# Target attention on eight cores: exponentials in place in PSUM, another order for the last two groups, the last four pairs in halves, all eight GpSimd pairs without a break

## The chip, the cores and the metric

The kernel runs on 8 cores of one Trainium2 chip, each with its own eighth of the users and with no exchange between cores. The metric is the device time of the slowest core in microseconds. Before the change it is 194.84 us, the median of 3 runs (194.68 to 196.11).

## The reference

For each of 1024 users there are 200 keys of 128 numbers, a query and a mask. An MLP gives each key a score, a masked softmax makes weights of the scores, and the output is the weighted sum of the keys:

```python
att_in = jnp.concatenate([qe, keys, qe - keys, qe * keys], axis=-1)   # 512 wide
h = jax.nn.relu(att_in @ W1 + b1)                                     # 256 wide
h = jax.nn.relu(h @ W2 + b2)                                          # 128 wide
scores = (h @ W3 + b3)[..., 0]
scores = jnp.where(mask_bool, scores, jnp.float32(-10000.0))
probs = jax.nn.softmax(scores, axis=-1) * mask_bool.astype(scores.dtype)
denom = probs.sum(axis=-1, keepdims=True)
probs = jnp.where(denom > 0, probs / jnp.maximum(denom, 1e-12), jnp.zeros_like(probs))
user_interest = jnp.einsum('bn,bnd->bd', probs, keys)
```

## The kernel before

A core has 128 users, worked in 64 pairs (0 to 63) of two users, that is of 400 keys. The keys lie transposed in SBUF (128 features by 400 keys), and all of them stay there. The pairs form nine groups: seven of eight pairs (groups 0 to 6), then group 7 (pairs 56 to 59) and group 8 (pairs 60 to 63).

For a pair, DVE makes the layer 1 weights of both users (`weights`, L541). PE runs layer 1 (L721: four fp32 matmuls of 200 columns in two passes each) into `layer1_ps`, ACT evicts it with bias and relu (`hidden_layer1`, L444) and rounds it to a high part (`high1`, L453), DVE subtracts for a low part (`low1`, L558), PE runs layer 2 as six matmuls of the parts (L743), and ACT evicts that (`hidden_layer2`, L459; DVE for the first 16 pairs, L567). The last two pairs, 62 and 63, aren't split: layer 2 runs there as whole fp32 matmuls. For a group, PE scores its pairs into one row per pair of one PSUM bank (`score`, L759: fp32 matmuls that spread the rows over four quadrants of 32 partitions), DVE overwrites masked scores (`hide_masked`, L583) and finds the maxima (`find_top`, L589), ACT makes the exponentials into an SBUF tile (`exponentials`, L477), DVE multiplies them by the mask and sums them (`sums`, L599), bounds the sum (`bound_sums`, L607) and inverts it (`invert`, L613).

The weights of the keys stand on single partitions then and must reach all 128. For groups 0 to 6 SP writes the rows to DRAM (`kept_dram`, four transfers, L353) and reads them back broadcast (`spread`, four transfers of two pairs, L364). For groups 7 and 8 PE spreads them by matmuls with a row of ones (`spread_by_pe`, L781) into banks that are free by then, and the inverses of group 8 by four more (L790). DVE multiplies keys and weights and sums them, once for each user of a pair (`pool_keys`, L625). Of group 6 the pairs 49 to 55 are taken from it: GpSimd multiplies (`products`, L406; four of them after the inverse of group 7, three after that of group 8) and ACT sums (`sum_products`, L467). `normalise` (L640) multiplies a group's results by the inverses, and SP stores the last results (L395).

The order on each engine is written out by step: in step t, DVE makes the weights of pair t, PE runs layer 1 of pair t - 2 and layer 2 of pair t - 5, ACT evicts layer 1 of pair t - 2, and so on; the LAG constants say how many steps after a group's last pair its score and what follows are due. Within a step PE takes layer 1, layer 2 and then a score that is due. Pooling takes one pair per step, from step last + 13 of its group on (last + 12 for group 5). Groups 5 and 6 are hurried by one step, and group 7 has steps of its own. After the steps each engine has its list for the end. Engines wait by semaphores with constants; layer 1 of a pair waits for the eviction of the pair two before, a low part for its high part, layer 2 for the low part, and a score for the evictions of all its pairs.

## Time and profile before

| what | us |
|---|---|
| median of 3 runs | 194.84 |
| profiled execution, its own time | 196.0 |
| span of its slowest core (5), first to last instruction | 193.7 |
| span of the fastest core (1) | 189.1 |
| granted TensorE clock, mean, core 5 | 0.994 |

The rows below are of the profiled execution; what holds in them for core 5 is meant when no core is named. PE is TensorE's matmuls and PEld its weight loads, DVE is VectorE, ACT is ScalarE, POOL is GpSimd, SP issues the transfers. In a timeline a row has its start in us from the span's start, its duration, the engine, the line and operation, and in brackets the idle time before it with what ended it; an "x8" has that many instructions merged.

### The profile page before, as it was taken

Reading aid. Unit: us, or ns where it says so; the run is one execution under the profiler, and the core shown is the slowest. Engines: PE = TensorE matmul, PEld = TensorE weight load, DVE = VectorE, ACT = ScalarE, POOL = GpSimd, SP = SyncE. Lnnn points to the kernel's source line nnn. Section 1 sums busy time; section 2 is a strip of 40 time slices with the busy share of each in tenths; the row PEclk is TensorE's granted clock in tenths of the full one; section 3 lists DMA queues with packets and bytes.
Section 4 is the critical chain, followed back from the end, with each engine's and each line's share of the span. In section 5 each row is a group of like instructions: output and inputs, shape, how many; then the busy total and the mean of one; then the engine's idle time right before and its main releaser. Section 6 shows DMA issues by size and latency. Waiting matters only on the chain.

```text
span 193.7 us, 3687 instructions; the slowest of 8 cores (189.1 to 193.7 us)
## 1 busy us (share of the span) xinstructions
PE 183.5 (95%) x1077; PEld 168.5 (87%) x1077; DVE 175.3 (90%) x536; ACT 170.7 (88%) x433; POOL 7.8 (4%) x12
## 2 busy tenths in 40 slices
PE   7399999999999999999999999999999999999970
PEld 7398999979998899979997999979998999798430
DVE  0358999998999999999999999999999999988695
ACT  3049999968999799999999999999999999999585
POOL 2000000000000000000000000000000000000173
PEclk9999999999999999999999999999999999999997
DMA  6779999999083007600460029200750084004900
GB/s 136 171 221 303 343 344 333 323 338 325 40 197 149 0 3 107 242 0 1 76 268 3 2 17 237 98 0 3 135 208 5 3 179 165 0 0 31 323 2 3
DMA packets 7891, 25.84 MB, mean 133 GB/s; under 512 B 1480, under 2 KB 2240, under 8 KB 7872
## 3 DMA queue, kind: packets, MB, share of 16 engines
q1 hardware_dynamic: 7728, 25.41, 44.1%
q10 hardware_dynamic: 144, 0.20, 0.6%
q8 instruction: 8, 0.13, 0.3%
q14 instruction: 11, 0.09, 0.2%
HBM read 25.46 MB, written 0.16 MB: 132 GB/s over the span
## 4 chain that ended last, share of the span: by engine, by line
PE 88%; DMA 4%; POOL 3%; ACT 1%; DVE 1%; issue 1%; POOLq 0%; ACTq 0%; DVEq 0%
PE layer_ps L721 46%; PE layer_ps L743 35%; PE score_ps L759 6%; DMA first_sb<-first 4%; POOL spread L406 3%; PE layer_ps L707 1%; ACT hidden L444 1%; DVE spread L625 1%; POOLq L150 0%; ACT spread L467 0%; DVE kept L599 0%; ACT exps L477 0%; DVE pooled L640 0%; DVE kept L613 0%; ACTq L150 0%
## 5 line engine op out<-in xcount | busy, mean ns | idle before, releaser
L444 ACT ACTIVATE hidden<-layer_ps,biases 128x200 f32<-128x200 f32 x256 | 94.7, 526 | 8.1 <-PE layer_ps L721 7.8
L721 PE MATMUL layer_ps<-keys,user_weights 128*128 128x200 f32 x512 | 99.6, 339 | 0.2 <-ACT hidden L444 0.2
L721 PEld LDWEIGHTS layer_ps<-keys,user_weights 128*128 128x128 f32 x512 | 90.1, 193 | 5.1 <-issue 4.4
L558 DVE TENSOR_TENSOR hidden_low<-hidden,hidden_high 128x800 fp32r<-128x800 f32 x62 | 61.3, 988 | 1.9 <-ACT hidden_high L453 1.6
L453 ACT CAST hidden_high<-hidden 128x800 fp32r<-128x800 f32 x61 | 59.8, 980 | 0.6
L541 DVE SCALAR_TENSOR_TENSOR user_weights<-first_sb,key_weights 128x256 f32<-128x256 f32 x128 | 56.0, 480 | 0.0
L743 PE MATMUL layer_ps<-hidden_high,w_high 128*128 128x400 f32 x124 | 51.5, 415 | 0.0
L743 PE MATMUL layer_ps<-hidden_low,w_high 128*128 128x400 f32 x124 | 42.8, 345 | 0.0
L743 PE MATMUL layer_ps<-hidden_high,w_low 128*128 128x400 f32 x124 | 42.7, 344 | 0.0
L459 ACT ACTIVATE hidden<-layer_ps,second_sb 128x400 f32<-128x400 f32 x48 | 35.6, 742 | 1.5 <-PE layer_ps L743 1.5
L625 DVE SCALAR_TENSOR_TENSOR spread<-keys,spread 128x200 f32<-128x200 f32 x98 | 31.7, 363 | 0.0
L743 PEld LDWEIGHTS layer_ps<-hidden_high,w_high 128*128 128x128 f32 x124 | 23.4, 189 | 0.7 <-issue 0.7
L743 PEld LDWEIGHTS layer_ps<-hidden_high,w_low 128*128 128x128 f32 x124 | 23.5, 189 | 0.0
L743 PEld LDWEIGHTS layer_ps<-hidden_low,w_high 128*128 128x128 f32 x124 | 23.3, 188 | 0.0
L406 POOL TENSOR_TENSOR spread<-spread,keys 128x400 f32<-128x400 f32 x7 | 6.5, 953 | 182.4 <-DVE spread L625 181.4
L759 PE MATMUL score_ps<-hidden,w_window 128*32 128x400 f32 x128 | 12.6, 506 | 0.0
L567 DVE TENSOR_SCALAR hidden<-layer_ps,second_sb 128x400 f32<-128x400 f32 x16 | 10.1, 632 | 1.2 <-PE layer_ps L743 0.8
L625 DVE DVE_READ_ACCUMULATOR spread<-keys,spread 128x1 f32 x98 | 8.2, 84 | 0.0
L759 PEld LDWEIGHTS score_ps<-hidden,w_window 128*32 128x32 f32 x128 | 3.2, 109 | 5.6 <-issue 5.6
L477 ACT ACTIVATE exps<-score_ps,minus_top 128x200 f32<-128x200 f32 x18 | 7.7, 448 | 0.0
L599 DVE SCALAR_TENSOR_TENSOR kept<-mask_int,exps 128x200 f32<-128x200 int32 x18 | 6.2, 375 | 1.6 <-ACT exps L477 1.6
L431 ACT ACTIVATE biases<-layer_ps,second_sb 128x128 f32<-128x128 f32 x2 | 0.6, 366 | 7.5 <-PE layer_ps L707 7.5
(45 smaller groups left out, 69.4 us busy)
## 6 DMA issues: line engine op xcount, KB each, us to landing
keys<-keys_t SPq DMA_DIRECT2D x15, 800.0 KB, 20.8
spread<-kept_dram SPq DMA_DIRECT2D x28, 402.0 KB, 6.0
keys<-keys_t SPq DMA_DIRECT2D x3, 200.0 KB, 8.9
first_sb<-first SPq DMA_DIRECT2D x1, 576.0 KB, 7.2
mask_int<-mask SPq DMA_DIRECT2D x28, 3.1 KB
kept_dram<-kept SPq DMA_DIRECT2D x28, 3.1 KB
keys<-keys_t ACTq DMA_DIRECT2D x1, 200.0 KB, 7.3
second_sb<-second SPq DMA_DIRECT2D x1, 129.5 KB, 7.7
```

Source lines behind the costliest of these rows:

```text
L406: nc.gpsimd.tensor_tensor(spread_of(pair), spread_of(pair), keys[:, pair], ALU.mult).then_inc(products_done, 1)
L444: last = nc.scalar.activation(hidden1[:, b, h, users(s)], layer1_ps[:, ps, h, users(s)], ACT.Relu, bias=biases[:, h, user:user + 1])
L453: nc.scalar.copy(hidden1_high[:, b], hidden1[:, pair % HIDDEN1_BUFS]).then_inc(high1_by_act, 1)
L459: nc.scalar.activation(hidden2[:, pair % HIDDEN2_BUFS], layer2_ps[:, pair % LAYER2_BUFS, 0:W], ACT.Relu, bias=b2_sb[:, 0:1]).then_inc(hidd ...
L477: nc.scalar.activation(exps[:, g % EXPS_BUFS, s], score_ps[:, g % SCORE_BUFS, users(s)], ACT.Exp, bias=minus_top[:, g % 2, s:s + 1], accum ...
L541: last = nc.vector.scalar_tensor_tensor(out=user_weights[:, b, s], in0=w1_prod, scalar=queries[:, user:user + 1], in1=key_weights[:], op0= ...
L558: nc.vector.tensor_tensor(hidden1_low[:, b], hidden1[:, pair % HIDDEN1_BUFS], hidden1_high[:, b].bitcast(F32), ALU.subtract).then_inc(low1 ...
L567: nc.vector.tensor_scalar(hidden2[:, b], layer2_ps[:, pair % LAYER2_BUFS, 0:W], b2_sb[:, 0:1], 0.0, ALU.add, ALU.max).then_inc(hidden2_by_ ...
L625: last = nc.vector.scalar_tensor_tensor(out=weights_of_keys[:, users(s)], in0=keys[:, pair, users(s)], scalar=1.0, in1=weights_of_keys[:, ...
L721: last = nc.tensor.matmul(layer1_ps[:, ps, h, users(s)], user_weights[:, b, s, h * P:(h + 1) * P], keys[:, pair, users(s)], start=True, st ...
L743: last = nc.tensor.matmul(layer2_ps[:, ps, 0:W], w[:, h], x[:, h], start=(n == 0), stop=(n == len(parts) - 1))
L759: last = nc.tensor.matmul(score_ps[QUADRANT * q:QUADRANT * (q + 1), g % SCORE_BUFS, 0:W], w3_window[:, MOST_ROWS - 1 - row:MOST_ROWS - 1 - ...
```

## The change

- Exponentials are written over the scores in their PSUM bank, and their sums into two further columns of it; DVE reads both there. PSUM is one tile of eight banks, `banks`, of which the old names are parts. A score now waits for the sums and the bound of the group two before, and `sums` of groups 0 to 7 for both halves of the exponentials.
- Pooling begins at last + 12 for all groups. Group 5 is no longer hurried, groups 6 and 7 are: score at last + 6 and ahead of that step's layer 2, masks and maxima at last + 6, exponentials and sums at last + 7. At steps 63 and 64 ACT evicts layer 2 ahead of layer 1.
- Masks and kept rows move in transfers of four rows (one for each quadrant), two for a group of eight, where there were four of two rows.
- The weights of group 7 are spread ahead of the last pair's layer 2. That layer 2, its eviction, and of group 8 the scores, masks, maxima, exponentials and spreads are done in two halves (a user of each pair each). The four matmuls for the last inverses go, since the second half's spread carries them. DVE pools all of group 7 ahead of the last masks.
- GpSimd multiplies eight pairs (48 to 55), one after another, as soon as low part 62 in number and the pooling of pair 47 are done; ACT sums one of them before the last evictions, two before and five after the last exponentials.
- Four instead of nine idle matmuls of 512 columns keep PE busy before the last spreads.

```diff
-LAG_POOL = 13
-
-HURRIED_LAG = {LAG_HIDE: 7, LAG_EXPS: 8, LAG_SUMS: 8, LAG_POOL: 12}
+LAG_POOL = 12
+
+
+LAG_SCORE_HURRIED = 6
+LAG_HIDE_HURRIED = 6
+LAG_EXPS_HURRIED = 7
+LAG_SUMS_HURRIED = 7
...
-POOLED_BY_ACT = 7
+POOLED_IN_TWOS = ()
+
+
+POOLED_BY_ACT = 8
+SUMMED_BEFORE_LAST_EVICTION = 1
 SUMMED_BETWEEN = 2
-MADE_BEFORE = 4
+EVICTED_FIRST_AT = (63, 64)
+FIRST_WHOLE = 62
+PRODUCTS_AFTER_LOW = 62
+POOLED_BEFORE_SCORES = 4
...
-WARM_SPREAD = 9
+WARM_SPREAD = 4
...
+    HURRIED = range(FIRST_BY_PE + 1 - HURRIED_GROUPS, FIRST_BY_PE + 1)
...
+    HURRIED_SCORE_STEP = {g: GROUP_LAST[g] + LAG_SCORE_HURRIED for g in HURRIED}
...
+        banks = psum("banks", [P, 8, 512])
+        layer1_ps = banks[:, 0:4].rearrange("p (b h) n -> p b h n", h=HALVES)
+        layer2_ps = banks[:, 4:6]
+        score_ps = banks[:, 6:8]
...
+        late_halves = banks[:, 4:8]
...
+            return score_ps[:, s if g == N_GROUPS - 1 else g % SCORE_BUFS]
...
+            return late_halves[:, at] if second else layer1_ps[:, at // HALVES, at % HALVES]
...
+                    sp.dma_start(row_step(mask_int, m, r), row_pairs(mask, g, r)).then_inc(mask_loaded[m], 16)
...
-                for q in range(QUADRANTS):
-                    sp.dma_start(rows_of(kept_dram, g, q),
-                                 kept[QUADRANT * q:QUADRANT * q + GROUPS[g] // QUADRANTS, g % 2]
-                                 ).then_inc(kept_written, 16)
-
-                sp.wait_ge(kept_written, 16 * QUADRANTS * (g + 1))
+                for r in range(GROUPS[g] // QUADRANTS):
+                    sp.dma_start(row_pairs(kept_dram, g, r), row_step(kept, g % 2, r)).then_inc(kept_written, 16)
...
-            pool.wait_ge(inverse_done, FIRST_BY_PE + 1)
+            pool.wait_ge(low1_by_dve, PRODUCTS_AFTER_LOW)
             wait_pooled(pool, BY_ACT[0] - 1)
-            for pair in BY_ACT[:MADE_BEFORE]:
-                products(pair)
-
-            pool.wait_ge(inverse_done, N_GROUPS)
-            for pair in BY_ACT[MADE_BEFORE:]:
+            for pair in BY_ACT:
...
-                wait(act, denominator_done, g - 1)
-                wait(act, kept_done, g - EXPS_BUFS + 1)
                 for s in range(2):
-                    nc.scalar.activation(exps[:, g % EXPS_BUFS, s], score_ps[:, g % SCORE_BUFS, users(s)], ACT.Exp,
-                                         bias=minus_top[:, g % 2, s:s + 1], accum_out=exp_sum[:, g % 2, s:s + 1]
-                                         ).then_inc(exps_done, 1)
+                    if s == 1 and g == N_GROUPS - 1:
+
+                        act.wait_ge(minus_top_done, N_GROUPS + 1)
+                    scores = exp_bank(g, s)[:, users(s)]
+                    nc.scalar.activation(scores, scores, ACT.Exp, bias=minus_top[:, g % 2, s:s + 1],
+                                         accum_out=exp_sums(g)[:, s:s + 1]).then_inc(exps_done, 1)
...
+                for g in due(HURRIED_EXPS_STEP, t):
+                    exponentials(g)
+                for pair in pairs_at(t, LAG_HIDDEN2):
+                    if pair in HIDDEN2_BY_ACT and t in EVICTED_FIRST_AT:
+                        hidden_layer2(pair)
...
-                for g in due(LATE_HIDE_STEP, t):
-                    exponentials(g)
-            for pair in BY_ACT[:SUMMED_BETWEEN]:
+            for pair in BY_ACT[:SUMMED_BEFORE_LAST_EVICTION]:
+                sum_products(pair)
+            for s in range(2):
+
+                act.wait_ge(layer2_done, N_PAIRS + s)
+                act.wait_ge(scores_done, GROUP_OF[N_PAIRS - 1 - HIDDEN2_BUFS] + 1)
+                nc.scalar.activation(hidden2[:, (N_PAIRS - 1) % HIDDEN2_BUFS, users(s)],
+                                     layer2_ps[:, 1 - s, users(s)], ACT.Relu,
+                                     bias=b2_sb[:, 0:1]).then_inc(hidden2_by_act, 1)
+            for pair in BY_ACT[SUMMED_BEFORE_LAST_EVICTION:SUMMED_BEFORE_LAST_EVICTION + SUMMED_BETWEEN]:
                 sum_products(pair)
             exponentials(N_GROUPS - 1)
-            for pair in BY_ACT[SUMMED_BETWEEN:]:
+            for pair in BY_ACT[SUMMED_BEFORE_LAST_EVICTION + SUMMED_BETWEEN:]:
...
+                nc.vector.copy_predicated(exp_bank(g, s)[:, users(s)],
+                                          masked[:, g % MASKED_BUFS, users(s)].bitcast(I32),
+                                          masked_score[:, 0:1].to_broadcast([P, N_KEYS])).then_inc(masked_hidden, 1)
...
-                    dve.wait_ge(exps_done, 2 * g + s + 1)
-                    last = nc.vector.scalar_tensor_tensor(
+                    dve.wait_ge(exps_done, 2 * g + (s + 1 if g == N_GROUPS - 1 else 2))
+                    nc.vector.scalar_tensor_tensor(
                         out=kept[:, g % 2, users(s)], in0=mask_int[:, g % MASK_BUFS, users(s)], scalar=0.0,
-                        in1=exps[:, g % EXPS_BUFS, s], op0=ALU.is_gt, op1=ALU.mult, accum_out=kept_sum[:, s:s + 1])
-                last.then_inc(kept_done, 1)
+                        in1=exp_bank(g, s)[:, users(s)], op0=ALU.is_gt, op1=ALU.mult,
+                        accum_out=kept_sum[:, s:s + 1]).then_inc(kept_done, 1)
...
+                dve.wait_ge(spread_done, GROUPS[FIRST_BY_PE] * last_group * (1 + s) + at + 1)
+                pool_user(pair, s, late_bank(at, last_group and s == 1)).then_inc(pooled_late, 1)
...
-            for pair in BEFORE_SCORES:
-                pool_keys(pair)
-            hide_masked(N_GROUPS - 1)
-            find_top(N_GROUPS - 1)
-            pool_keys(AFTER_TOP[0])
+
+            for pair in LAST_BUT_ONE[:POOLED_BEFORE_SCORES]:
+                for s in range(2):
+                    pool_late(pair, s)
+            hide_last(0)
+            find_last_top(0)
+            for pair in LAST_BUT_ONE[POOLED_BEFORE_SCORES:]:
+                for s in range(2):
+                    pool_late(pair, s)
+            hide_last(1)
+            find_last_top(1)
+            normalise(FIRST_BY_PE)
...
-            for pair in AFTER_TOP[1:]:
-                pool_keys(pair)
-            normalise(FIRST_BY_PE)
-            for pair in range(GROUP_START[-1], N_PAIRS):
-                pool_keys(pair)
+            for s in range(2):
+                for pair in range(GROUP_START[-1], N_PAIRS):
+                    pool_late(pair, s)
...
-                wait(pe, exps_done, 2 * (g - SCORE_BUFS + 1))
+                wait(pe, kept_done, 2 * (g - SCORE_BUFS + 1))
+                wait(pe, denominator_done, g - SCORE_BUFS + 1)
...
+                wait_hidden2(pe, pair - LAYER2_BUFS + s)
+                for h in range(HALVES):
+                    last = nc.tensor.matmul(layer2_ps[:, 1 - s, users(s)], w2_sb[:, h],
+                                            hidden1[:, pair % HIDDEN1_BUFS, h, users(s)],
+                                            start=(h == 0), stop=(h == HALVES - 1))
+                last.then_inc(layer2_done, 1)
...
+                pe.wait_ge(hidden2_by_act, len(HIDDEN2_BY_ACT) + s)
+                if s == 1:
+
+                    pe.wait_ge(inverse_done, FIRST_BY_PE + 1)
+                for q in range(QUADRANTS):
+                    last = nc.tensor.matmul(score_ps[QUADRANT * q:QUADRANT * (q + 1), s, users(s)],
+                                            w3_window[:, MOST_ROWS - 1:MOST_ROWS - 1 + QUADRANT],
+                                            hidden2[:, (GROUP_START[-1] + q) % HIDDEN2_BUFS, users(s)],
...
+            def spread_last(s):
+
+                if s == 0:
+                    pe.wait_ge(kept_done, 2 * N_GROUPS - 1)
+                    pe.wait_ge(normalised, FIRST_BY_PE)
+                else:
+                    pe.wait_ge(inverse_done, N_GROUPS)
+                columns = slice(0, N_KEYS) if s == 0 else slice(N_KEYS, ROW)
+                for q in range(QUADRANTS):
+                    rows = slice(QUADRANT * q, QUADRANT * (q + 1))
+                    last = nc.tensor.matmul(late_bank(q, s == 1)[:, columns], first_rows[rows, :],
+                                            kept[rows, (N_GROUPS - 1) % 2, columns], start=True, stop=True
+                                            ).then_inc(spread_done, 1)
...
+                for g in due(HURRIED_SCORE_STEP, t):
+                    score(g)
                 for pair in pairs_at(t, LAG_LAYER2):
-                    layer2(pair)
+                    if pair < N_PAIRS - 1:
+                        layer2(pair)
                 for g in due(SCORE_STEP, t):
                     score(g)
 
-            for pair in range(FIRST_PAIR_BY_PE, GROUP_START[-1]):
-                spread_by_pe(pair)
-            score(N_GROUPS - 1)
+            spread_last_but_one()
+            for s in range(2):
+                layer2_last(s)
+            for s in range(2):
+                score_last(s)
             for _ in range(WARM_SPREAD):
                 nc.tensor.matmul(layer2_ps[:, 0], w2_high[:, 0], hidden1_high[:, 0].rearrange("p h n -> p (h n)")[:, 0:512],
                                  start=True, stop=True)
-            for pair in range(GROUP_START[-1], N_PAIRS):
-                spread_by_pe(pair)
-            spread_last_inverses()
+            for s in range(2):
+                spread_last(s)
```

The order of PE around step 61 (L721 layer 1, L743 layer 2, L759 score; of group 6 here), before:

```order
L721 MATMUL layer_ps<-keys,user_weights 128x200 x4
L743 MATMUL layer_ps<-hidden_high,w_high 128x400
L743 MATMUL layer_ps<-hidden_high,w_low 128x400
L743 MATMUL layer_ps<-hidden_low,w_high 128x400
L743 MATMUL layer_ps<-hidden_high,w_high 128x400
L743 MATMUL layer_ps<-hidden_high,w_low 128x400
L743 MATMUL layer_ps<-hidden_low,w_high 128x400
L759 MATMUL score_ps<-hidden,w_window 32x400 x8
L721 MATMUL layer_ps<-keys,user_weights 128x200 x4
```

and now (L789, L811 and L828 are the same three):

```order
L789 MATMUL banks<-keys,user_weights 128x200 x4
L828 MATMUL banks<-hidden,w_window 32x400 x8
L811 MATMUL banks<-hidden_high,w_high 128x400
L811 MATMUL banks<-hidden_high,w_low 128x400
L811 MATMUL banks<-hidden_low,w_high 128x400
L811 MATMUL banks<-hidden_high,w_high 128x400
L811 MATMUL banks<-hidden_high,w_low 128x400
L811 MATMUL banks<-hidden_low,w_high 128x400
L789 MATMUL banks<-keys,user_weights 128x200 x4
```

The score of eight matmuls stood behind layer 2 of pair 56 and stands ahead of it now. The end of PE's program, before (L781 and L790 are the spreads, L811 the matmuls that keep PE busy):

```order
L743 MATMUL layer_ps<-hidden_high,w_high 128x400
L743 MATMUL layer_ps<-hidden_high,w_low 128x400
L743 MATMUL layer_ps<-hidden_low,w_high 128x400
L743 MATMUL layer_ps<-hidden,second_sb 128x400 x4
L781 MATMUL layer_ps<-kept,first_rows 128x402 x4
L759 MATMUL score_ps<-hidden,w_window 32x400 x4
L811 MATMUL layer_ps<-hidden_high,w_high 128x512 x9
L781 MATMUL layer_ps<-kept,first_rows 128x400 x2
L781 MATMUL score_ps<-kept,first_rows 128x400 x2
L790 MATMUL layer_ps<-kept,first_rows 128x2 x4
```

and now (L863 and L876 spreads, L838 and L850 the layer 2 and the scores in halves, L901 the ones that keep PE busy):

```order
L811 MATMUL banks<-hidden_high,w_high 128x400
L811 MATMUL banks<-hidden_high,w_low 128x400
L811 MATMUL banks<-hidden_low,w_high 128x400
L811 MATMUL banks<-hidden,second_sb 128x400 x2
L863 MATMUL banks<-kept,first_rows 128x402 x4
L838 MATMUL banks<-hidden,second_sb 128x200 x4
L850 MATMUL banks<-hidden,w_window 32x200 x8
L901 MATMUL banks<-hidden_high,w_high 128x512 x4
L876 MATMUL banks<-kept,first_rows 128x200 x4
L876 MATMUL banks<-kept,first_rows 128x202 x4
```

The first spread went ahead of the last pair's layer 2, and what follows it is in halves. DVE at the end, before (L625 pooling, L583 masks, L589 maxima, L599, L607 and L613 sums, bound and inverse, L640 normalising):

```order
L625 SCALAR_TENSOR_TENSOR layer_ps,pooled<-keys,layer_ps 128x200 x4
L583 COPY_PREDICATED score_ps<-masked,masked_score 128x400
L589 TENSOR_REDUCE minus_top<-score_ps 128x2
L625 SCALAR_TENSOR_TENSOR layer_ps,pooled<-keys,layer_ps 128x200 x2
L599 SCALAR_TENSOR_TENSOR kept,kept_sum<-mask_int,exps 128x200 x2
L607 SCALAR_TENSOR_TENSOR denominator<-exp_sum,kept_sum 128x2
L613 RECIPROCAL kept<-denominator 128x2
L625 SCALAR_TENSOR_TENSOR layer_ps,pooled<-keys,layer_ps 128x200 x2
L640 TENSOR_TENSOR pooled<-pooled,layer_ps 128x8
L625 SCALAR_TENSOR_TENSOR layer_ps,pooled<-keys,layer_ps 128x200 x4
L625 SCALAR_TENSOR_TENSOR score_ps,pooled<-keys,score_ps 128x200 x4
L640 TENSOR_TENSOR pooled<-pooled,layer_ps 128x8
```

and now (L668 pooling, L633 masks, L641 maxima, L651, L659 and L665 sums, bound and inverse, L697 normalising):

```order
L668 SCALAR_TENSOR_TENSOR banks,pooled<-keys,banks 128x200 x8
L633 COPY_PREDICATED banks<-masked,masked_score 128x200
L641 TENSOR_REDUCE minus_top<-banks 128x1
L633 COPY_PREDICATED banks<-masked,masked_score 128x200
L641 TENSOR_REDUCE minus_top<-banks 128x1
L697 TENSOR_TENSOR pooled<-pooled,banks 128x8
L651 SCALAR_TENSOR_TENSOR kept,kept_sum<-mask_int,banks 128x200 x2
L659 SCALAR_TENSOR_TENSOR denominator<-banks,kept_sum 128x2
L665 RECIPROCAL kept<-denominator 128x2
L668 SCALAR_TENSOR_TENSOR banks,pooled<-keys,banks 128x200 x8
L697 TENSOR_TENSOR pooled<-pooled,banks 128x8
L697 TENSOR_TENSOR pooled<-pooled,spread 128x16
```

All eight poolings of group 7 moved ahead of the last masks, masks and maxima come as four operations on halves, and nothing of group 7 but its normalising stands behind them.

## Rows read from the trace of the kernel before

**Rows 1.** Page, part 1: busy us (share of the span) and instructions of each engine.

```profile
PE 183.5 (95%) x1077; PEld 168.5 (87%) x1077; DVE 175.3 (90%) x536; ACT 170.7 (88%) x433; POOL 7.8 (4%) x12
```

**Rows 2.** Windows: busy us of each engine in one period of eight pairs, core 5.

```profile
core 5: us, PE busy (x) PEld busy (x) DVE busy (x) ACT busy (x) POOL busy (x), PEclk, DMA share, GB/s
...
100.00:121.30 21.30, 21.30 (x130) 19.97 (x130) 20.83 (x67) 21.14 (x54) 0.00 (x0) 1.00 0.29 67
```

**Rows 3.** Timeline (start us, duration us), DVE, inverse and first later pooling of group 2.

```profile
90.53 0.17 DVE L613 RECIPROCAL kept<-denominator 128x2 f32<-128x2 f32 x1
...
96.91 0.37 DVE L625 SCALAR_TENSOR_TENSOR spread<-keys,spread 128x200 f32<-128x200 f32 x1
```

**Rows 4.** Timeline, SP's DMA issues for the same group.

```profile
90.72 1.35 SPq L353 DMA_DIRECT2D kept_dram<-kept  x4
93.05 1.75 SPq L364 DMA_DIRECT2D spread<-kept_dram  x4
```

**Rows 5.** First spread transfer of group 2, then all 28: us from issue to landing.

```profile
DMA to landing us min/median/max: 4.7/4.7/4.7
...
DMA to landing us min/median/max: 4.7/6.0/7.1
```

**Rows 6.** Timeline, pair 40: DVE makes its low part, PE begins its layer 2.

```profile
119.00 0.99 DVE L558 TENSOR_TENSOR hidden_low<-hidden,hidden_high 128x800 fp32r<-128x800 f32 x1 [0.17 <-ACT hidden_high L453]
...
122.29 0.49 PE L743 MATMUL layer_ps<-hidden_high,w_high 128*128 128x400 f32 x1
```

**Rows 7.** Timeline, core 5, PE and ACT around the score of group 6.

```profile
163.59 1.51 PE L721 MATMUL layer_ps<-keys,user_weights 128*128 128x200 f32 x8
...
164.97 0.88 ACT L459 ACTIVATE hidden<-layer_ps,second_sb 128x400 f32<-128x400 f32 x1
...
166.13 1.55 PE L759 MATMUL score_ps<-hidden,w_window 128*32 128x400 f32 x16
...
167.46 0.92 ACT L459 ACTIVATE hidden<-layer_ps,second_sb 128x400 f32<-128x400 f32 x1
```

**Rows 8.** Timeline, core 1, the same eviction on ACT and the same score on PE.

```profile
160.25 0.86 ACT L459 ACTIVATE hidden<-layer_ps,second_sb 128x400 f32<-128x400 f32 x1
...
161.46 1.55 PE L759 MATMUL score_ps<-hidden,w_window 128*32 128x400 f32 x16
```

**Rows 9.** Timeline, core 5, all engines, the end.

```profile
179.61 2.85 PE L743 MATMUL layer_ps<-hidden,second_sb 128*128 128x400 f32 x8
...
180.30 0.42 ACT L477 ACTIVATE exps<-score_ps,minus_top 128x200 f32<-128x200 f32 x1
...
182.54 0.31 PEld L781 LDWEIGHTS layer_ps<-kept,first_rows 32*128 32x128 f32 x8 [0.72 <-DVE kept L613]
...
183.27 3.74 POOL L406 TENSOR_TENSOR spread<-spread,keys 128x400 f32<-128x400 f32 x4 [181.43 <-DVE spread L625]
...
183.51 0.37 DVE L625 SCALAR_TENSOR_TENSOR layer_ps<-keys,layer_ps 128x200 f32<-128x200 f32 x1 [0.39 <-PE layer_ps L781]
...
184.77 0.63 DVE L583 COPY_PREDICATED_SCALAR score_ps<-masked,masked_score 128x400 f32 x1
...
185.44 0.57 DVE L589 TENSOR_REDUCE minus_top<-score_ps 128x2 f32<-128x400 f32 x1
...
186.67 0.56 DVE L599 SCALAR_TENSOR_TENSOR kept<-mask_int,exps 128x200 f32<-128x200 int32 x1
...
187.16 0.36 DVE L599 SCALAR_TENSOR_TENSOR kept<-mask_int,exps 128x200 f32<-128x200 int32 x1
...
188.69 0.37 DVE L625 SCALAR_TENSOR_TENSOR layer_ps<-keys,layer_ps 128x200 f32<-128x200 f32 x1
...
191.14 0.36 ACT L467 ACTIVATE spread<-spread 128x200 f32<-128x200 f32 x1
...
191.41 0.16 DVE L640 TENSOR_TENSOR pooled<-pooled,layer_ps 128x8 f32<-128x8 f32 x1
...
191.89 0.34 SPq L395 DMA_DIRECT2D out<-pooled  x1
```

179 lines of the change are left out of this document (92 added, 87 removed).

## The prediction

> **What bounds the kernel now.** I read the page first: PE is busy for 183.5 of the span's 193.7 us, DVE 175.3, ACT 170.7, GpSimd 7.8 [rows 1]. Then the windows of a middle stretch: over 21.3 us, which is one period of eight pairs and a score, PE has no gap at all, ACT is busy for 21.14 and DVE for 20.83 [rows 2]. So PE sets the pace of the pairs, and the two others follow with 0.16 and 0.47 us to spare. Last the timeline of the end. PE runs the two whole layer 2 from 179.61, then waits for the inverse of group 7: the loading for the spread starts at 182.54, 0.72 us idle, released by DVE [rows 9]. From there to the store at 191.89 DVE is the bound, working without a gap of note, with ACT's sums of GpSimd's products close behind: the last of them starts at 191.14 [rows 9]. A change to the end is therefore worth what it takes off this DVE chain, or off the moment at which it starts; and an edit in the middle is worth nothing unless it makes PE wait.
>
> **The middle: exponentials in PSUM, lags, transfers.** The 16 exponentials of groups 0 to 7 write into the score bank instead of SBUF, and DVE reads them there. A DVE operation of 200 columns from PSUM costs 0.325 us of its engine's time (eight of them from 188.69, the last one's latency included, to 191.41 [rows 9]: 0.34), and by their rows one of them lasts 0.37, against 0.36 for a sum from SBUF (183.51 and 187.16 [rows 9]); two per group are well under 0.1 us of DVE in 21.3. On ACT a write to PSUM isn't shown; it is worth between -0.1 and +0.1 us a group by the same difference, and I take zero. PE hides both.
>
> LAG_POOL 12 instead of 13 lets DVE reach a group's first pooling one step (2.3 to 2.5 us) sooner. In group 2 the inverse ends at 90.70, and DVE is at the pooling of the step now used at 96.91 [rows 3]. The spread is issued at 93.05 [rows 4] and lands 4.7 later [rows 5], at 97.75. Two kept transfers instead of four take away two of four issues, 0.67 of their 1.35 us [rows 4], so 97.08: DVE waits about 0.2 us per group at a landing of 4.7, and 2.6 at the longest of all 28, 7.1. The first transfer of a group is the first in the queue, so I take 0.2 to 0.8. Behind the waiting pooling stand the low part and the next weights. Low part 40 is done at 119.99, and PE begins its layer 2 at 122.29 [rows 6]: 2.3 us of cover, and 0.47 us of slack come back each period [rows 2]. I take nothing. The masks' fewer issues are hidden by loads issued far ahead.
>
> **Step 61: the score of group 6 ahead of layer 2.** PE begins layer 1 at 163.59 and has issued it by 164.95 (its row of 1.51 us runs into the next one) and would go straight to the score, which needs the eviction of pair 55: ACT does it from 164.97 for 0.88, to 165.85 [rows 7]. Now layer 2 of pair 56 fills that time; after the change PE stands idle for some 0.95 us. It is the same on another core (eviction 160.25 + 0.86, score 161.46 [rows 8]). PE's later work moves by it: nothing to win, 0 to 0.95 to lose, and I take 0.9, as the order of ACT before it is unchanged. The score (1.5) then ends at 167.4, layer 2 of pair 56 at 168.6, and ACT, which evicted it at 167.46 [rows 7], is 1.1 late, but doesn't add to PE's delay: its backlog is worked off before the pairs need it, as far as I can follow both through steps 62 to 65. Three steps of 2.45 us ((21.3 - 1.5) / 8 [rows 2], rounded down) lead to 175.95, layer 1 of pair 63 to 177.3, the score of group 7 (half of 1.5, and the change of weights) to 178.2, layer 2 of pairs 60 and 61 (1.1 each) to 179.3 and 180.4, and that of pair 62 (half of 2.85 [rows 9]) to 181.8.
>
> **The start of the end.** The score of group 7 now comes before layer 2 of pair 60, and masks and maxima are done at 179.4. ACT evicts pair 60 (179.35), then takes the exponentials at 179.9 instead of 180.30 [rows 9]. DVE's sums wait for both halves: +0.95, so 180.85; two sums 0.6, the two small operations 0.4 and their latency: the inverse is there at 181.95, where now it is at 182.5. PE is free at 181.8. So the spread starts 0.55 us sooner.
>
> **DVE's chain from there.** The first pooling from PSUM follows 0.97 us behind the spread (182.54 to 183.51 [rows 9]): 182.95. What stood in front is gone: pair 47 is pooled earlier, pair 48 by GpSimd (four operations, 1.15 us, now between 181.55 and 183.12). Eight poolings x 0.325: 185.55. The four operations on halves: 400 columns cost 0.63 and 0.57 [rows 9], two columns 0.16; halfway 0.40 and 0.37, together 1.55 (at least 1.2, at most 2.4 if a half costs as much as the whole): 187.05. The score of the first half is there by 184.9, so PE isn't late. Normalising group 7: 187.2. First sums beside the second exponential, second sums at 187.65 (its exponential starts at 187.1, +0.51 to the sum, as at 180.30): 188.0. The bound and the inverse: 188.4. Eight poolings: 191.0. Two products: 191.4. Spreads of 200 columns (about 0.5 us) are ready at 188.1 and 189.0, before DVE asks for them; the four extra matmuls of the last inverses are gone, which DVE was not waiting for.
> ACT: the second exponential ends at 187.6, then ten sums x 0.36 [rows 9]: 191.2, with the last one's latency 191.4. GpSimd starts at 180.2, and eight products x 0.935 (3.74 for four [rows 9]) end at 187.7, long before they are needed. So both engines end together, and the last normalisation can go at 191.4. The store is issued at 191.55 to 191.6 instead of 191.89: **0.3 us sooner**. The profiled execution took 196.0 (span 193.7, 2.3 around it), so 195.7; the runs' median is 194.84, and the same 0.3 gives **194.5**.
>
> One row bears on the place of the products. The first of the last two sums took 0.56 us, from 186.67, while GpSimd's four products ran to 187.01; the second, after that, took 0.36 [rows 9]. The Trainium skill (SBUF — State Buffer, "SBUF: two separate sides") says that a VectorE operation with two SBUF inputs and a GpSimd operation that reads SBUF lock each other out for a whole instruction. By that rule the new sums, with one input in PSUM, are free of GpSimd, as my sum has them; by the row alone they could lose 0.2 us, half of the gain.
>
> **Rivals.**
> (a) *No stall at step 61*: the eviction is back in time, or ACT catches up. For it: ACT's lag can shrink with the later exponentials of group 5. Against: the same gap on two cores. ACT without idle time reaches the exponentials of group 7 at 178.9, PE is 0.9 sooner too, and all of the end follows: 1.2 us in all instead of 0.3, **193.5**.
> (b) *The end gives nothing*: halves cost nearly as much as wholes (2.2 instead of 1.55), or the sums are hit by GpSimd. For it: a two-column operation already costs 0.16. Against: a pooling of 200 columns takes 0.325. 0.65 - 0.3 more than now: **195.2**.
> (c) *Slower: DVE waits for spreads until PE waits for DVE.* Place: the first pooling of groups 1 to 5. For it: three engines are within 0.5 us of each other [rows 2], and one step of lead is taken away. DVE's lag grows by the wait less 0.47 a group, and PE feels it beyond 2.3: it decides from a wait of 0.93 (5 x 0.46 = 2.3), that is from a landing 7.1 us after the inverse, where mine is 6.4 and today's is 7.05 [rows 3 to 5]. If a first transfer takes 5.9 us, near the 6.0 that is the median of all 28, the wait is 1.4 and the price 5 x 0.93 - 2.3 = 2.35 us, with my gain **196.9**. Against: the wait of group 2 comes out at 0.2.
> The Trainium skill (DMA: Bandwidth & Descriptors, "Anatomy of one DMA") speaks for (c): about 2.0 us of a transfer are fixed, most of it the receipt of the write, whatever the size. By that the spread would be issued at 90.72 + 0.34 + 2.0 = 93.06, nothing of the 0.67 is saved, and the wait is 0.84 us a group, an estimate just under the point. The trace has only 1.3 us from the last kept issue to the spread's.
>
> **Chances.** The forecast 0.60; (a) 0.20; (b) 0.10; (c) 0.10. A measurement of this kernel can tell about 1%, 1.95 us. (a) with more of the end's waits gone reaches below 192.9 in half its cases: faster 0.10. (c) is above 196.8 in six of ten cases: slower 0.06. Within 1%: 0.84. The range reaches past (a) on one side, for the halves at their lower bound (-0.35), and past (b) on the other: 193.0 to 195.9.
>
> **What would show it.** Right: PE idle for 0.9 us before the score of group 6; no waits of PE in the middle; DVE idle for about 1 us before the first pooling from PSUM, then busy to the end; its poolings of the last group from 188.4 on this core's clock; the last store 0.3 us sooner, with ACT's last sum beside it. Halves at 0.40 and 0.37. Wrong: no idle time at step 61 (a); copies and maxima of halves over 0.5 us (b); waits of DVE on the spread of 0.9 us or more, and PE waiting for low parts (c); a GpSimd product much over 0.95 us, which would make ACT last.

## The result and the profile after

The median of 7 executions of the changed kernel is 197.83 us, beside 194.84 us for 7 of the kernel before: the ratio is 1.013, with a 95% interval of 1.0083 to 1.0176. So it is slower, by about 2.5 us, and lies outside the range. One execution in which a die was disturbed took 217.88 us and has no part in the ratio. The profiled execution took 196.8 us.

The page's first part and its chain, of the slowest core, 3; the first row answers to [rows 1]:

```profile
span 195.0 us, 3669 instructions; the slowest of 8 cores (188.7 to 195.0 us)
...
PE 182.5 (94%) x1084; PEld 166.7 (85%) x1084; DVE 173.9 (89%) x534; ACT 171.1 (88%) x438; POOL 8.7 (4%) x13
...
DVE 38%; PE 36%; DMA 14%; issue 6%; ACT 3%; SPq 1%; DVEq 0%; ACTq 0%
PE banks L789 19%; PE banks L811 14%; DVE hidden_low L594 11%; DVE user_weights L577 9%; DMA spread<-kept_dram 8%; DVE spread L668 8%; DMA first_sb<-first 3%; DMA kept_dram<-kept 3%; PE banks L828 3%; DVE banks L668 3%; ACT hidden L467 2%; DVE kept L651 2%; DVE banks L619 1%; SPq L382 1%; ACT banks L502 1%
```

The busy times are nearly those of before. What is new is in the chain: spread transfers hold 8% of it and kept transfers 3%, and DVE's work a good third. The engines still do the same work; DVE now waits for the transfers, and PE for DVE. The waits of core 3 (us in total, times, longest) say where:

```profile
DVE spread L668 <- DMA spread<-kept_dram: 5.9, 5, 2.8
PEld banks L811 <- DVE hidden_low L594: 3.9, 4, 2.0
PE banks L811 <- DVE hidden_low L594: 2.3, 3, 1.7
PE banks L828 <- ACT hidden L482: 0.8, 1, 0.8
```

DVE waits for spreads (the pooling is L668), behind it the low part is late, and PE waits for that: the waits that rival (c) named, though it looked for them in groups 1 to 5. The last line is the idle time at step 61. The timelines of DVE, then SP, then PE of core 3 show the two places, group 0 at 55.70 and group 1 at 79.60; the SP row answers to [rows 4]:

```profile
55.70 0.37 DVE L668 SCALAR_TENSOR_TENSOR spread<-keys,spread 128x200 f32<-128x200 f32 x1 [1.41 <-DMA spread<-kept_dram]
...
79.60 0.37 DVE L668 SCALAR_TENSOR_TENSOR spread<-keys,spread 128x200 f32<-128x200 f32 x1 [2.76 <-DMA spread<-kept_dram]
...
100.96 0.37 DVE L668 SCALAR_TENSOR_TENSOR spread<-keys,spread 128x200 f32<-128x200 f32 x1 [0.76 <-DMA spread<-kept_dram]
```

```profile
70.55 1.04 SPq L382 DMA_DIRECT2D kept_dram<-kept  x2
73.43 2.74 SPq L391 DMA_DIRECT2D spread<-kept_dram  x4
```

```profile
81.22 0.45 PE L811 MATMUL banks<-hidden_high,w_high 128*128 128x400 f32 x1 [1.73 <-DVE hidden_low L594]
```

From the first kept issue to the first spread issue 2.88 us pass (73.43 - 70.55), and the chain puts the landing at 79.58 (73.43 + 6.15): 9.0 us in all, where the prediction had 6.4 from the inverse. The chain of core 3 (start, duration):

```profile
49.80 5.88 DMA spread<-kept_dram
71.09 2.33 DMA kept_dram<-kept
73.43 6.15 DMA spread<-kept_dram
```

Not every core loses. The table is read from the timelines of all eight cores of this one execution: the start of the first score (group 0), the time from it to the score of group 1 and from that to the score of group 2, the time from the first score to the last store, and of group 1 the time from kept issue to spread issue, that from spread issue to landing, and DVE's wait. Before, the two intervals are 21.26 and the sum to the last store is 150.87 on seven cores, 151.04 on one.

| core | first score | 0 to 1 | 1 to 2 | to last store | kept to spread issue | landing | DVE waits, groups 0 / 1 |
|---|---|---|---|---|---|---|---|
| 0 | 36.88 | 21.27 | 21.26 | 150.56 | 3.18 | 4.1 | - / 0.97 |
| 1 | 39.06 | 22.17 | 23.11 | 153.29 | 3.80 | 5.0 | 1.19 / 2.51 |
| 2 | 38.19 | 21.26 | 21.39 | 150.65 | 3.19 | 4.3 | - / 1.17 |
| 3 | 39.32 | 22.38 | 23.37 | 153.84 | 2.88 | 6.1 | 1.41 / 2.76 |
| 4 | 36.36 | 21.26 | 21.26 | 150.52 | 2.82 | 4.2 | - / 0.70 |
| 5 | 39.46 | 21.76 | 23.13 | 152.93 | 4.49 | 4.3 | 0.76 / 2.54 |
| 6 | 39.63 | 22.01 | 23.21 | 153.26 | 3.97 | 4.9 | 1.02 / 2.62 |
| 7 | 37.57 | 21.26 | 21.26 | 150.57 | 3.03 | 4.2 | - / 0.96 |

Four cores gain 0.2 to 0.35 us over 150.87, and four lose 2.1 to 3.0, all of it in the first two intervals. The losers are those whose first score is late: a core whose loads come late has slower spread transfers too (in group 0 they land after 5.2 to 5.9 us on these four and after 3.9 to 4.3 on the others), and so the loss falls on the cores that end last anyway. The profiled executions hide a part of it, since core 5 of before happened to start late (first score 41.02).

The end, core 0 (one that didn't lose), answers to [rows 9]: PE's weight load for the spread of group 7, GpSimd's eight products, DVE from the first pooling in PSUM, and the last store:

```profile
178.01 0.31 PEld L863 LDWEIGHTS banks<-kept,first_rows 32*128 32x128 f32 x8 [0.78 <-DVE kept L665]
```

```profile
176.17 7.44 POOL L433 TENSOR_TENSOR spread<-spread,keys 128x400 f32<-128x400 f32 x8 [174.34 <-DVE spread L668]
```

```profile
178.99 0.37 DVE L668 SCALAR_TENSOR_TENSOR banks<-keys,banks 128x200 f32<-128x200 f32 x1 [0.89 <-PE banks L863]
...
181.54 0.42 DVE L633 COPY_PREDICATED_SCALAR banks<-masked,masked_score 128x200 f32 x1
182.00 0.37 DVE L641 TENSOR_REDUCE minus_top<-banks 128x1 f32<-128x200 f32 x1
...
183.09 0.36 DVE L651 SCALAR_TENSOR_TENSOR kept<-mask_int,banks 128x200 f32<-128x200 int32 x1
...
184.24 0.17 DVE L665 RECIPROCAL kept<-denominator 128x2 f32<-128x2 f32 x1
...
187.02 0.16 DVE L697 TENSOR_TENSOR pooled<-pooled,banks 128x8 f32<-128x8 f32 x1
```

```profile
187.44 0.34 SPq L422 DMA_DIRECT2D out<-pooled  x1
```

Step 61 on core 5 answers to [rows 7]:

```profile
166.76 1.55 PE L828 MATMUL banks<-hidden,w_window 128*32 128x400 f32 x16 [0.83 <-ACT hidden L482]
```

### The profile page after: what moved, and what is told of

It is laid out like the page before. It is cut to its first block, busy times and chain, and to the rows that moved or that the text cites. A ratio compares the mean times of both kernels' runs of the same rounds, so it can differ in the third digit from the quotient of the medians.

```text
span 195.0 us, 3669 instructions; the slowest of 8 cores (188.7 to 195.0 us)
## 1 busy us (share of the span) xinstructions
PE 182.5 (94%) x1084; PEld 166.7 (85%) x1084; DVE 173.9 (89%) x534; ACT 171.1 (88%) x438; POOL 8.7 (4%) x13
## 4 chain that ended last, share of the span: by engine, by line
DVE 38%; PE 36%; DMA 14%; issue 6%; ACT 3%; SPq 1%; DVEq 0%; ACTq 0%
PE banks L789 19%; PE banks L811 14%; DVE hidden_low L594 11%; DVE user_weights L577 9%; DMA spread<-kept_dram 8%; DVE spread L668 8%; DMA first_sb<-first 3%; DMA kept_dram<-kept 3%; PE banks L828 3%; DVE banks L668 3%; ACT hidden L467 2%; DVE kept L651 2%; DVE banks L619 1%; SPq L382 1%; ACT banks L502 1%
## 5 line engine op out<-in xcount | busy, mean ns | idle before, releaser
L467 ACT ACTIVATE hidden<-banks,biases 128x200 f32<-128x200 f32 x256 | 93.2, 510 | 10.5 <-PE banks L789 9.2
L789 PE MATMUL banks<-keys,user_weights 128*128 128x200 f32 x512 | 98.9, 337 | 0.5 <-DVE user_weights L577 0.3
L789 PEld LDWEIGHTS banks<-keys,user_weights 128*128 128x128 f32 x512 | 89.3, 192 | 4.9 <-issue 4.3
L811 PE MATMUL banks<-hidden_high,w_high 128*128 128x400 f32 x124 | 51.1, 412 | 2.3 <-DVE hidden_low L594 2.3
L811 PE MATMUL banks<-hidden_low,w_high 128*128 128x400 f32 x124 | 42.8, 345 | 0.0
L811 PE MATMUL banks<-hidden_high,w_low 128*128 128x400 f32 x124 | 42.7, 344 | 0.0
L668 DVE SCALAR_TENSOR_TENSOR spread<-keys,spread 128x200 f32<-128x200 f32 x96 | 31.1, 361 | 5.9 <-DMA spread<-kept_dram 5.9
L482 ACT ACTIVATE hidden<-banks,second_sb 128x400 f32<-128x400 f32 x47 | 33.5, 713 | 1.9 <-PE banks L811 1.7
L811 PEld LDWEIGHTS banks<-hidden_high,w_high 128*128 128x128 f32 x124 | 23.4, 189 | 4.9 <-DVE hidden_low L594 3.9
L811 PEld LDWEIGHTS banks<-hidden_high,w_low 128*128 128x128 f32 x124 | 23.4, 189 | 0.0
L811 PEld LDWEIGHTS banks<-hidden_low,w_high 128*128 128x128 f32 x124 | 23.3, 188 | 0.0
L828 PE MATMUL banks<-hidden,w_window 128*32 128x400 f32 x120 | 11.7, 505 | 0.8 <-ACT hidden L482 0.8
L828 PEld LDWEIGHTS banks<-hidden,w_window 128*32 128x32 f32 x120 | 3.2, 109 | 5.7 <-issue 5.7
L668 DVE DVE_READ_ACCUMULATOR spread<-keys,spread 128x1 f32 x96 | 7.9, 82 | 0.0
L651 DVE SCALAR_TENSOR_TENSOR kept<-mask_int,banks 128x200 f32<-128x200 int32 x18 | 5.8, 357 | 1.1 <-ACT banks L502 1.1
L668 DVE SCALAR_TENSOR_TENSOR banks<-keys,banks 128x200 f32<-128x200 f32 x16 | 5.2, 399 | 0.9 <-PE banks L863 0.9
```

What stands on the lines that cost most here:

```text
L467: last = nc.scalar.activation(hidden1[:, b, h, users(s)], layer1_ps[:, ps, h, users(s)], ACT.Relu, bias=biases[:, h, user:user + 1])
L482: nc.scalar.activation(hidden2[:, pair % HIDDEN2_BUFS], layer2_ps[:, pair % LAYER2_BUFS, 0:W], ACT.Relu, bias=b2_sb[:, 0:1]).then_inc(hidd ...
L651: nc.vector.scalar_tensor_tensor(out=kept[:, g % 2, users(s)], in0=mask_int[:, g % MASK_BUFS, users(s)], scalar=0.0, in1=exp_bank(g, s)[:, ...
L668: return nc.vector.scalar_tensor_tensor(out=weights_of_keys[:, users(s)], in0=keys[:, pair, users(s)], scalar=1.0, in1=weights_of_keys[:, ...
L789: last = nc.tensor.matmul(layer1_ps[:, ps, h, users(s)], user_weights[:, b, s, h * P:(h + 1) * P], keys[:, pair, users(s)], start=True, st ...
L811: last = nc.tensor.matmul(layer2_ps[:, ps, 0:W], w[:, h], x[:, h], start=(n == 0), stop=(n == len(parts) - 1))
```

## The experiments

Theory A: LAG_POOL 12 alone makes the loss; it takes away the lead that hid the transfers of groups 0 and 1. Theory B: the new form of the transfers (four rows each, strided over the quadrants) makes them slower. "Total" below is the time from the first score to the last store of a core, as in the table above. Where a number for a group's lag was changed in several ways, a table POOL_LAGS (one number for each of groups 0 to 6) stands for LAG_POOL, and POOLED_IN_TWOS names a step at which DVE pools two pairs, so that the groups behind it are not pushed back.

**1. The kernel before with the new lag.**

```diff
-LAG_POOL = 13
+LAG_POOL = 12
```

> The kernel before with one number changed: later poolings begin at last + 12 for every group instead of last + 13. Theory A (the earlier step makes DVE wait for the first spread transfer of groups 0 and 1, its lag passes the 2.3 us of cover, and PE waits for low parts): DVE waits of 1 us and more near 55 and 75 us, PE waiting for low parts by 1 to 3 us on the slow cores, 196.5 to 198. Rival B (the kept rows' transfers of four rows are what is slow, in group 1 above all): those transfers are the old ones here, waits stay under 1 us, within 0.5 us of before. Rival C (exponentials in PSUM, with the score waiting for the sums): also no change here, 194.8.

197.93 us against 195.59, ratio 1.0123 (1.0097 to 1.0149). Totals are 153.56 to 154.69 on four cores (0, 2, 5, 6) and 150.93 to 151.83 on the others; 150.87 is what before has. On cores 1, 4 and 7, whose spreads land early, group 0 still costs 0.35 to 0.83 us: its kept write took 3.5 to 3.7 us there. The waits of core 5 and the two poolings, under the old lines (L625 pooling, L558 low part, L743 layer 2):

```profile
DVE spread L625 <- DMA spread<-kept_dram: 5.4, 4, 2.7
...
PE layer_ps L743 <- DVE hidden_low L558: 3.1, 3, 1.7
```

```profile
55.85 0.37 DVE L625 SCALAR_TENSOR_TENSOR spread<-keys,spread 128x200 f32<-128x200 f32 x1 [2.16 <-DMA spread<-kept_dram]
...
79.73 0.37 DVE L625 SCALAR_TENSOR_TENSOR spread<-keys,spread 128x200 f32<-128x200 f32 x1 [2.73 <-DMA spread<-kept_dram]
```

One number makes the whole loss, with the same waits at the same two groups. Theory A holds.

**2. The kernel before with the new transfers.**

```diff
-                for q in range(QUADRANTS):
-                    sp.dma_start(rows_of(kept_dram, g, q),
...
+                for r in range(GROUPS[g] // QUADRANTS):
+                    sp.dma_start(row_pairs(kept_dram, g, r), row_step(kept, g % 2, r)).then_inc(kept_written, 16)
```

The masks' transfers and the semaphore counts change with it.

> The kernel before with only the transfers of masks and kept rows as in the change (two of four rows instead of four of two). Theory A: nothing waits for them at last + 13, 194.8 within 0.5; the time from the first kept issue to the spread issue stays at 2.1 to 2.3 us, as in the change. Rival B: the kept write of group 1 takes 3 us and more here too, the landing comes 1 to 2 us later than before, and the time rises by 0.5 to 2 us. Rival C: 194.8.

195.73 against 195.59, ratio 0.9998 (0.9976 to 1.002), all intervals between scores as before. The total is 150.86 or 150.87 on seven cores; core 1 has 152.16, all of the excess behind the last score. Kept to spread issue in group 1 takes 2.18 to 2.40 us, where before has 2.06 to 2.36. Theory B falls, and so does the saving of 0.67 us.

**3. The changed kernel with the old lag.**

```diff
-LAG_POOL = 12
+LAG_POOL = 13
...
-POOLED_IN_TWOS = ()
+POOLED_IN_TWOS = (59,)
...
-            POOL_STEP[p] = max(GROUP_LAST[g] + (LAG_POOL_HURRIED if g in HURRIED else LAG_POOL), following)
+            POOL_STEP[p] = max(GROUP_LAST[g] + (LAG_POOL_HURRIED if g in HURRIED else LAG_POOL - (g == FIRST_BY_PE - 2)), following)
```

Group 5 stays at +12 (the last line).

> The changed kernel with last + 13 for groups 0 to 4 again (pairs 39 and 40 both in step 59, so that group 5 is pooled when it was). Theory A: no DVE wait for a spread over 0.5 us before 150 us, score 0 to score 2 at 42.5 us on every core as before, 194.5 (0.3 under before). Rival B: waits shrink by one step too, but group 1 keeps 1 us or more on some cores; 195 to 196. Rival C: no change against the changed kernel, 197.5.

194.51 against 195.59, ratio 0.9968 (0.9936 to 0.9999). The total is 150.53 to 150.56 on every core: 0.34 us less than before. That is what the rest of the change gives, with the idle time at step 61 still in it. DVE still waits 0.8 to 1.2 us for the spread of group 5 on five cores, beside PE's idle time at step 61.

**4. And the score of group 6 behind layer 2, as before.**

```diff
-                    score(g)
+                    if g == FIRST_BY_PE:
+                        score(g)
...
-                for g in due(SCORE_STEP, t):
+                for g in due(SCORE_STEP, t) + [g for g in due(HURRIED_SCORE_STEP, t) if g < FIRST_BY_PE]:
```

> The kernel after_lag13, and the score of group 6 behind layer 2 of pair 56 again. Theory A with the step-61 term of the prediction: PE's idle time of 0.8 us ahead of that score goes, and the end follows it by 0.8 to 1.2 us: 193.5. If the end doesn't start with PE but with ACT, which does its work of steps 61 to 66 without a gap, 194.2 to 194.5.

194.46 against 195.59, ratio 0.9948 (0.9926 to 0.9971). Three cores reach 149.65, 0.88 less than in experiment 3, and five stay at 150.40 to 150.97: the interval from the score of group 6 to that of group 7 is 10.37 on the three and 11.11 to 11.70 on the five. DVE of core 4, first pooling of group 5:

```profile
162.35 0.37 DVE L668 SCALAR_TENSOR_TENSOR spread<-keys,spread 128x200 f32<-128x200 f32 x1 [1.74 <-DMA spread<-kept_dram]
```

The idle time of step 61 is real, and worth 0.88, but it had hidden this wait: taken away by itself it helps only where group 5's spread is early. Group 5's +12 is the same fault as the others'.

**5. Lag 12 from group 2 on only.** Groups 0 and 1 are at 13.

```diff
+POOLED_IN_TWOS = (35,)
+POOL_LAGS = (13, 13, 12, 12, 12, 12, 10)
```

> The changed kernel with last + 13 for groups 0 and 1 alone (pairs 15 and 16 both in step 35), last + 12 from group 2 on. If the loss has its place in groups 0 and 1, as the score times of the changed kernel say: DVE waits of up to 0.8 us from group 2 on, no PE wait for low parts before 160 us, time as after_lag13, 0.3 to 0.6 under before. If any group's earlier step costs once DVE's lag has built up, 1 us or more over after_lag13.

195.32 against 194.96, ratio 1.0012 (0.9989 to 1.0034). Five cores have 150.56 or 150.57. Cores 0 and 4 have 151.84 and 151.40: DVE waits 0.62 to 1.69 us in each of the groups 2 to 5 there, and the scores come 0.03 to 0.36 late in a group, 0.5 to 0.6 in the interval behind group 6. That is the creeping form that (c) had, and it is worth 1.3 at most; waits of up to 0.8 were expected, and no wait of PE before 160 us. Core 3 has 151.91 for another reason: its first transfer of group 0 landed 9.2 us after its issue, and DVE waited 2.20 us at a lag of 13.

**6. Lag 12 for groups 0 and 1 only**, the counterpart.

```diff
+POOLED_IN_TWOS = (59,)
+POOL_LAGS = (12, 12, 13, 13, 13, 12, 10)
```

> The mirror: last + 12 for groups 0 and 1 alone, last + 13 for 2 to 4. Place in groups 0 and 1: all of the loss is back, score 0 to score 2 takes 44.8 to 45.8 us on the slow cores instead of 42.5, ratio 1.010 to 1.015. Otherwise near after_lag13.

197.94 against 194.96, ratio 1.0151 (1.0132 to 1.0171). Cores 1, 3, 5 and 6 have 152.80 to 154.79, with intervals such as 23.58 and 23.16, the others 150.54 to 151.64. These two groups alone bring all of the loss back.

**7. Lag 12 for group 0 only.**

```diff
+POOLED_IN_TWOS = (59,)
+POOL_LAGS = (12, 13, 13, 13, 13, 12, 10)
```

> Last + 12 for group 0 alone. The cover there seems to be 0.3 us only (a DVE wait of 0.76 cost PE 0.5, one of 1.19 cost 0.9): DVE waits 0.6 to 1.6 us near 55 us, score 0 to score 1 takes 0.4 to 1.1 us over 21.26 on the slow cores, score 1 to 2 stays at 21.26, 0.5 to 1.1 us over after_lag13. If the kept write of group 1 is slow by itself (2.8 to 4.7 us from first issue to spread issue, as in both kernels with last + 12), it is so here too, without cost at last + 13; if it is slow because DVE's program is shifted by the earlier pooling of group 1, it takes 2.2.

195.30 against 194.96, ratio 1.0033 (0.9998 to 1.0068). The first interval is 21.51 to 22.47 on five cores, and the second stays at 21.25 to 21.28: group 1 at 13 costs nothing, though its kept write is slow on all eight cores (2.60 to 4.73 us). Core 6, DVE in group 0, then SP in group 1:

```profile
56.32 0.37 DVE L669 SCALAR_TENSOR_TENSOR spread<-keys,spread 128x200 f32<-128x200 f32 x1 [1.49 <-DMA spread<-kept_dram]
```

```profile
71.17 1.04 SPq L383 DMA_DIRECT2D kept_dram<-kept  x2
75.77 1.28 SPq L392 DMA_DIRECT2D spread<-kept_dram  x3
```

The kept write of group 1 takes 4.60 us (75.77 - 71.17) though group 1 itself is pooled at the old step. So a group 0 that is pooled early slows the write of group 1. With group 1 at 12 too, that lengthens its wait: on the four losers of the changed kernel the write is 0.7 to 2.3 us slower than the 2.18 of the later groups. It isn't all of the wait, since core 3 waits 2.76 us with a write only 0.7 slower, and no run has group 1 alone at 12.

**8. Groups 0 to 5 at 13, the score of group 6 behind layer 2.** This takes what experiments 3 and 4 gave.

```diff
+POOLED_IN_TWOS = (64,)
+POOL_LAGS = (13, 13, 13, 13, 13, 13, 10)
...
-                    score(g)
+                    if g == FIRST_BY_PE:
+                        score(g)
...
-                for g in due(SCORE_STEP, t):
+                for g in due(SCORE_STEP, t) + [g for g in due(HURRIED_SCORE_STEP, t) if g < FIRST_BY_PE]:
```

> after_lag13_score61 with last + 13 for group 5 too (pairs 44 and 45 both in step 64, when DVE has no weights to make). There, five cores waited 1 to 1.7 us for the spread of group 5 and then lost 0.8 to 1.3 us against the three that didn't. Expected: 149.65 us from score 0 to the last store on every core, 1.2 under before, so 0.994 or a little less. If the waits come back in group 5, as after_lag13_score61.

193.11 against 194.96, ratio 0.9915 (0.9884 to 0.9946): it beats both kernels. The total is 149.65 to 149.67 on all eight cores, 1.22 less than before. So the end of the change is worth 1.22; before has no idle time at step 61, and in experiment 3 that idle time took 0.88 of it and left 0.34. No core has a wait of DVE for a spread. The chain of its page, and SP in group 1 and PE at the score of group 6, core 5 (no idle time ahead of it; before had none either, [rows 7]):

```profile
PE 88%; DVE 5%; DMA 3%; ACT 1%; issue 1%; DVEq 0%
```

```profile
67.82 1.04 SPq L383 DMA_DIRECT2D kept_dram<-kept  x2
70.00 1.27 SPq L392 DMA_DIRECT2D spread<-kept_dram  x3
```

```profile
163.78 1.55 PE L829 MATMUL banks<-hidden,w_window 128*32 128x400 f32 x16
```

**9. Kernel 8 with the exponentials in an SBUF tile.** ACT waits for the sums of the group before, since the tile is single.

```diff
-                    nc.scalar.activation(scores, scores, ACT.Exp, bias=minus_top[:, g % 2, s:s + 1],
+                    nc.scalar.activation(exps[:, s], scores, ACT.Exp, bias=minus_top[:, g % 2, s:s + 1],
...
-                        in1=exp_bank(g, s)[:, users(s)], op0=ALU.is_gt, op1=ALU.mult,
+                        in1=exps[:, s], op0=ALU.is_gt, op1=ALU.mult,
```

> best_all13 with the exponentials written to an SBUF tile, as in the kernel before (their sums stay in PSUM; ACT waits for the sums of the group before). The last two sums then have two SBUF inputs while GpSimd is inside its eight products. If the two engines lock each other out (the row of 0.56 us in the kernel before, and the Trainium skill, SBUF — State Buffer, SBUF: two separate sides), the first of these sums lasts 0.5 to 1.2 us instead of 0.35, and the last store comes 0.2 to 1 us later, unless ACT or GpSimd is last anyway. If the place of the operand doesn't matter: 149.65 us from score 0 to the last store, within 0.1.

194.79 against 195.43, ratio 0.9965 (0.9938 to 0.9992). The total is 150.64 to 150.83 on seven cores, 0.99 or more above kernel 8's, and 152.20 on core 5. The 0.99 lies between the scores of groups 7 and 8 (8.17 instead of 7.18). The two sums of group 7 on core 2 (DVE, then GpSimd), and the same rows of kernel 8:

```profile
177.62 0.65 DVE L654 SCALAR_TENSOR_TENSOR kept<-mask_int,exps 128x200 f32<-128x200 int32 x1 [0.75 <-ACT exps L505]
...
178.20 1.04 DVE L654 SCALAR_TENSOR_TENSOR kept<-mask_int,exps 128x200 f32<-128x200 int32 x1
```

```profile
177.01 7.66 POOL L435 TENSOR_TENSOR spread<-spread,keys 128x400 f32<-128x400 f32 x8 [175.18 <-DVE spread L671]
```

```profile
178.64 0.36 DVE L652 SCALAR_TENSOR_TENSOR kept<-mask_int,banks 128x200 f32<-128x200 int32 x1 [0.74 <-ACT banks L503]
...
178.93 0.36 DVE L652 SCALAR_TENSOR_TENSOR kept<-mask_int,banks 128x200 f32<-128x200 int32 x1
```

```profile
178.05 7.42 POOL L434 TENSOR_TENSOR spread<-spread,keys 128x400 f32<-128x400 f32 x8 [176.21 <-DVE spread L669]
```

Beside GpSimd the sums last 0.65 and 1.04 with both inputs in SBUF and 0.36 and 0.36 with one in PSUM; the excess, 0.97, is the 0.99 of the total. The expectation had the place wrong: the last two sums, of group 8, begin at 184.78, after GpSimd's last product (184.67), and last 0.36 and 0.37. The writing of exponentials into PSUM is what makes the products' new place free.

**10. Kernel 8 with six one-column writes in step 9**, which move all later instructions of DVE by six in the program.

```diff
+                if t == GROUPS[0] + 1:
+                    for n in range(6):
+                        nc.vector.memset(pad[:, n:n + 1], 0.0)
```

> best_all13 with six writes of one column on DVE in step 9 (0.1 us each at most), that is with DVE's program shifted by six instructions and all poolings where they are. In every kernel that pools group 0 from last + 12 on, group 1's kept rows took 2.6 to 4.7 us from first issue to spread issue, and two instruction transfers of queue 14 fell together near 70 us; at last + 13 it was 2.2 us and the two lay 4 to 8 us apart. If the position in DVE's program is what counts, the slow write of group 1 is back here, with no wait of DVE for a spread. If the time at which DVE pools is what counts, 2.2 us.

Timed once: 193.68 us. The total is 149.64 to 149.68, and kept to spread issue in group 1 is 2.17 to 2.19 on all cores. A shift of six places in DVE's program does not slow the write of group 1.

## Why the prediction was wrong

**The step that failed** is the one that priced LAG_POOL 12: "DVE waits about 0.2 us per group", "2.3 us of cover", "I take nothing". Both numbers are right where they were read, group 2 and pair 40, and wrong where it counts.

- *The wait.* It was read at group 2 of core 5. In groups 0 and 1 DVE waits 0.76 to 1.41 and 2.51 to 2.76 us on the four cores that lose. Half of the cores wait 1.2 or less in group 1 and not at all in group 0; landings like the 5.9 and 6.1 us of core 3 belong to the cores that set the time. [rows 5] is of core 5 alone, whose first transfers landed after 4.7 to 5.4 us (the 6.0 is of all four of a group); those of core 6 of before took 5.6 to 6.4. And group 0 had less lead than group 2: in before its spread landed 1.62 us ahead of the first pooling on core 5 and 0.04 to 0.92 on cores 0, 1, 3 and 6, where a step lasts 2.27 (60.70 - 58.43 below). One step less leaves waits of 0.65 to 2.2 us, an estimate from these numbers.
- *The cover.* It can be worked out from the table. In group 0 a wait of 1.19, 1.41, 0.76 and 1.02 lengthened the interval by 0.91, 1.12, 0.50 and 0.75 (22.17 - 21.26 and so on): 0.26 to 0.29 us are covered, not 2.3. DVE still evicts layer 2 of the first 16 pairs there (the last one at 57.62 in before), which the sum left out; that this is the reason was not tested. The trace of before has the small cover too (core 5, the first pooling of group 0, low part 17, the next pooling, layer 2 of pair 17; rows below): the low part is done at 60.00 (59.01 + 0.99), and PE begins at 60.95. That is 0.95 where pair 40 had 2.3, and one more pair pooled ahead of it (0.58, 59.01 - 58.43) leaves 0.37, an estimate. In group 1, 2.51 to 2.76 us cost 1.85 to 2.11: 0.65 to 0.67 covered behind a stalled group 0. On core 2, without such a stall, 1.17 cost 0.13, which leaves 1.04.
- *The transfer.* Two kept issues instead of four were to save 0.67 us. From group 2 on, kept to spread issue takes 2.14 to 2.20 us on most cores and 2.30 at most, where it was 2.06 to 2.67: nothing of note is saved. The two issues take 1.04 together where four took 1.35 [rows 4], and after them 1.1 us pass (2.15 - 1.04) where it was 0.7 to 1.0. The Trainium skill (DMA: Bandwidth & Descriptors, "Anatomy of one DMA", on transfers that GpSimd issues, where these are SP's) gives a fixed share of about 2.0 us, most of it the receipt of the write. The sum by it had come to nothing saved, but the trace divides the time otherwise: on core 5 of kernel 8 1.64 us pass from the last issue to the release of SP (68.36 to 70.00), the write's first packet starts 1.15 us after the first issue (67.82 to 68.97), and only 0.34 us lie behind its last packet.

```profile
58.43 0.37 DVE L625 SCALAR_TENSOR_TENSOR spread<-keys,spread 128x200 f32<-128x200 f32 x1
...
59.01 0.99 DVE L558 TENSOR_TENSOR hidden_low<-hidden,hidden_high 128x800 fp32r<-128x800 f32 x1
...
60.70 0.37 DVE L625 SCALAR_TENSOR_TENSOR spread<-keys,spread 128x200 f32<-128x200 f32 x1
...
60.95 0.48 PE L743 MATMUL layer_ps<-hidden_high,w_high 128*128 128x400 f32 x1
```

**Rival (c)** had the mechanism and, nearly, the size: 2.35 us lost against 2.4 to 3.3 (0.34 of gain added to the 2.1 to 3.0 of the table). Its place and form were wrong: it had 0.93 us of lag more in each of groups 1 to 5, felt by PE beyond 2.3, and the runs show 0.5 to 1.1 in group 0 and 1.9 to 2.1 in group 1, after which next to nothing grows. That a sum over five groups came near the size is partly luck. Experiment 5 shows its form to be real, but worth 1.3 us at most. Its chance of 0.10 was too low, since one core's group 2 was the only evidence against it.

**The end.** Counted from the first score, since core 5 of before started late: the spread starts at 141.13 (178.01 - 36.88), where before had 141.52 (182.54 - 41.02), so 0.39 sooner, and 0.55 was expected. The first pooling follows after 0.98 (0.97 expected), eight poolings take 2.55 (2.6), the four operations on halves 1.48 (1.55), from there to the last poolings 1.30 (1.35), these 2.70 (2.6), each from the differences of the rows above; masks and maxima of a half 0.42 and 0.37 (0.40 and 0.37). GpSimd's products end at 146.73 (183.61 - 36.88; 146.7 expected). The store is 0.3 us sooner than before (150.56 against 150.87), as expected. The sums stand free of GpSimd, as the rule on the two sides of SBUF (the Trainium skill, SBUF — State Buffer, "SBUF: two separate sides") has it: the one at 183.09 lasts 0.36 while the products run to 183.61. Experiment 9 shows both sides of that rule: the first two products of its core 2 end at 178.05 and 179.02, and each of the two sums ends 0.22 us after one of them (178.27 and 179.25), as if it had waited for the product in progress.

**Step 61.** PE stands idle for 0.83 us on core 5 (about 0.9 expected). Rival (a) priced its absence at 0.9, and experiments 3 and 4 show 0.88.

**Why the kept write of group 1 is slow.** Over the eighty cores of ten profiled executions (before and experiments 1 to 8, and after) it is issued 29.1 to 29.2 us after the first score on 47, and takes 2.06 to 2.46 us to the spread's issue; on the 33 where it comes 0.5 us later or more (29.7 to 32.4) it takes 2.60 to 4.73. One of the 33 is core 3 of experiment 5, at a lag of 13 and with group 0 late for its landing. So the slow write goes with lateness, at either lag. What a late write meets stands in the packets in which the DMA engines move it. Core 5 of after, with the first kept issue at 70.06 and the spread's at 74.55: the queues from 71 to 72 us, then the busy slices and the queues from 72 to 73.79, then the queues from 73.79 to 74.4 (packets, MB, share):

```profile
q1 hardware_dynamic: 14, 0.01, 4.3%
...
DMA  0000000009000000000000000000900000000000
...
q14 instruction: 2, 0.02, 8.6%
...
q1 hardware_dynamic: 2, 0.00, 0.8%
```

Fourteen of the write's sixteen packets (q1) start before 72. Then only two packets of instructions (q14, 8 KB each) start, at 72.41 for 1.39 us and at 73.26 for 1.08, and the write's last data packet starts at 73.80, where the first of these ends. It is so on all 33 cores: a data packet of the write starts 0.002 or 0.003 us from the end of an instruction packet. It is so on none of the 47, where the last data packet starts 1.93 us after the issue at the latest and the instruction packet 2.2 us at the earliest. A late write therefore has a packet that waits for a load of instructions. Half a microsecond is enough: on the cores of after that don't stall (0, 2 and 7) the instruction packet starts 31.4 us after the first score, as it does on three cores of before (1, 4 and 7), but the write is issued 29.73 us after it instead of 29.17, later by 0.56, about the 0.58 of the one pair more that DVE has pooled, and its last data packet is due at 31.50 (29.73 + 1.77). Which engine's instructions they are was not found out, and no run moved them onto a write that is on time: in experiment 10 they start 2.2 us or more after the issue and miss it. Open, too, is why the write of group 0 takes 2.1 to 4.5 us in all kernels, before included; no such packet stands in its way.

## What to carry to other kernels

Price a shorter lead at the group where it is least covered, on the core whose transfers are slowest, and not where the trace is calm: here 2.3 us of cover in the middle were 0.3 at the start. A change of several parts can lose by one number and gain by the others, so time each by itself: the best kernel took the end of this change and left LAG_POOL at 13. An idle time can hide another wait, and then both must go together (0.88 us on three cores with one removed, on all eight with both).

## What the runs showed of the hardware

- A small write to DRAM has a time of its own that the number of issues hardly touches: in group 1 2.06 to 2.46 us from first issue to release for 6 KB in two or four transfers.
- A packet of instructions (8 KB, 0.3 to 2.0 us) can hold up a packet of a kernel's own transfer: with one in the way the same write takes 2.60 to 4.73 us, though the DMA engines are nearly idle.
- A first spread transfer of 402 KB lands 3.3 to 7.1 us after its issue, once 9.2, and it goes by core: in experiment 10 four cores have 5.4 us and more in every group and start their first score at 39.33 to 40.32, the other four 4.9 at most and 38.10 to 39.23. In the changed kernel, cores 1, 5 and 6 have 5.2 to 5.4 in group 0 and 3.7 or 3.8 in group 2.
- A VectorE operation with both inputs in SBUF takes 1.04 us beside a running GpSimd product instead of 0.36, and 0.36 with one input in PSUM.
- In experiment 9 core 5 has a total 1.4 to 1.6 us above the others': PE stood idle for 1.71 us before the spread at 181.62, and from 182.5 to 186.5 its granted clock is 0.57 of 2.4 GHz on average, with part of that stretch at the lower level of 1.2. Eight matmuls of layer 2 took 2.70 us instead of 1.62. A wait of 1.14 us on core 2 left the clock at 1.00.

```profile
182.50:186.50 4.00, 4.00 (x29) 2.66 (x25) 3.10 (x17) 1.69 (x7) 4.00 (x5) 0.57 0.07 16
```
